# Three transformer layers on eight cores: the maxima's transposes later, Pool's work in pieces, fillers and transfers in another order

**Trace summary.** One profiled execution on the slowest core, in us unless ns is written; L12 is line 12 of the kernel. 1 busy time (PEld: TensorE's weight loads), 2 busy tenths in 40 slices (PEclk: granted clock), 3 DMA queues, 4 the chain that ended last, 5 costly groups with the idle time before them and its releaser, 6 DMA issues. The chain is left out here.

```text
span 1385.8 us, 20141 instructions; the slowest of 8 cores (1361.9 to 1385.8 us)
## 1 busy us (share of the span) xinstructions
PE 1178.0 (85%) x7385; PEld 765.7 (55%) x7385; DVE 826.0 (60%) x1993; ACT 638.9 (46%) x1006; POOL 227.1 (16%) x165
## 2 busy tenths in 40 slices
PE   5995889889997789797997788989999759888985
PEld 3453643434434679696987664444533438765444
DVE  6887858676743664747345557766585273545524
ACT  3333446565674233242434525666656424354463
POOL 1000210102002162415001001010100040057012
PEclk9999989999998699898998888989899879898597
DMA  7730111120203222200000020202020310013210
GB/s 173 172 113 1 35 31 45 38 57 5 57 1 112 87 80 83 90 1 0 1 1 1 3 59 5 57 6 57 5 57 1 121 47 22 1 41 82 70 59 9
DMA packets 20934, 65.28 MB, mean 47 GB/s; under 512 B 6952, under 2 KB 11032, under 8 KB 18916
## 3 DMA queue, kind: packets, MB, share of 16 engines
q1 hardware_dynamic: 18208, 59.56, 15.0%
q0 software_dynamic: 2304, 3.54, 1.1%
q10 hardware_dynamic: 324, 0.89, 0.3%
HBM read 42.55 MB, written 0.33 MB: 31 GB/s over the span
## 5 line engine op out<-in xcount | busy, mean ns | idle before, releaser
L1097 DVE TENSOR_REDUCE n_stats<-a_psM 128x1 f32<-128x512 f32 x520 | 330.6, 685 | 124.3 <-PE a_psM L1228 97.2
L957 ACT ACTIVATE a_shared<-a_psS 128x1024 f32<-128x1024 f32 (+1 forms) x320 | 285.6, 940 | 184.6 <-PE a_psS L1254 183.9
L1743 DVE TENSOR_TENSOR g_gl<-g_g,g_gh 128x512 fp32r<-128x512 f32 (+1 forms) x99 | 87.1, 882 | 183.8 <-ACT g_g L1711 183.5
L1228 PE MATMUL a_psM<-a_kh,a_qz 64*128 64x512 f32 x468 | 174.1, 493 | 15.5 <-DVE n_stats L1097 5.0
L1268 PE MATMUL a_psO<-a_shared,a_v 128*32 128x512 f32 (+1 forms) x1280 | 172.5, 614 | 0.8 <-ACT a_shared L957 0.7
L1254 PE MATMUL a_psS<-a_qr,a_kr 55*128 55x512 f32 (+1 forms) x640 | 157.9, 439 | 6.1 <-ACT a_shared L957 3.2
L1228 PEld LDWEIGHTS a_psM<-a_kh,a_qz 64*128 64x128 f32 x468 | 72.3, 196 | 154.8 <-DVE n_stats L1097 121.4
L1254 PEld LDWEIGHTS a_psS<-a_qr,a_kr 55*128 55x128 f32 x640 | 87.1, 208 | 40.2 <-ACT a_shared L957 24.5
L1710 ACT ACTIVATE g_gh<-g_psU,f_b1e 128x512 fp32r<-128x512 f32 (+1 forms) x63 | 41.6, 661 | 119.4 <-PE g_psU L1772 119.3
L1787 PE MATMUL g_psA<-f_W2H,g_gh 128*128 128x288 f32 x234 | 71.6, 306 | 13.3 <-DVE g_gl L1743 8.5
L1787 PE MATMUL g_psA<-f_W2L,g_gh 128*128 128x288 f32 x234 | 71.1, 304 | 0.0
(11 more groups left out here) (323 smaller groups left out, 2295.1 us busy)
## 6 DMA issues: line engine op xcount, KB each, us to landing
r_wc<-in_w_cond SPq DMA_DIRECT2D x6, 1741.5 KB
f_raw<-in_w SPq DMA_DIRECT2D x5, 1728.0 KB, 8.6
f_raw<-in_w SPq DMA_DIRECT2D x6, 1296.0 KB, 11.0
room<-in_wqkv SPq DMA_DIRECT2D x3, 2304.0 KB, 9.4
a_qr<-a_qh SPq DMA_DIRECT2D x64, 72.0 KB
a_kr<-a_kh SPq DMA_DIRECT2D x56, 72.0 KB
a_qz<-a_qh SPq DMA_DIRECT2D x64, 36.0 KB
a_qr<-a_ql SPq DMA_DIRECT2D x32, 72.0 KB
```

Of the source, the lines that this page charges most:

```text
L957: act.activation(probs[kt % 2][:, 2 * pr:2 * pr + 2, :], psS[:, 2 * pr:2 * pr + 2, 0:QW], ACT.Exp, scale=SCALE).then_inc(ex, 1)
L1097: r = dve.tensor_reduce(mx[:, h * TPW + t, c:c + 1], ps, AX, ALU.max)
L1228: r = pe.matmul(ps, qz[n % 2][rows, h % 2, t * P:(t + 1) * P], kh[unit % 2][rows, keys], start=True, stop=True)
L1743: dve.tensor_tensor(gl[:, g % GS, :], g32[:, g % GS, :], gh[:, g % GS, :].bitcast(F32), ALU.subtract).then_inc(glow, 1)
```

**Timings so far.**

| what | value |
|---|---|
| time, median of 3 runs | 1385.4 us |
| the profiled execution: time, span of its slowest core | 1387.52 us, 1385.8 us |
| spans of the eight cores | 1361.9 to 1385.8 us |
| granted TensorE clock, mean of a core | 0.895 to 0.911 of full speed |
| TensorE busy (matmuls) | 1178.0 us, 85% |
| VectorE busy | 826.0 us, 60% |
| ScalarE busy | 638.9 us, 46% |
| Pool busy | 227.1 us, 16%, 165 instructions |

**Computes.**

```python
x = rotate(x, cond)                                   # x + ((z R) - z) U^T
# layer 0
h = modulate(ln(x), shift, scale)
q, k, v = heads(h @ w_qkv + b_qkv)
attn = softmax(einsum("bhqd,bhkd->bhqk", q, k) * hd ** -0.5)
x = x + g_msa * (heads_joined(attn @ v) @ w_proj + b_proj)
xf = modulate(ln(x), shift, scale)
cw = gates of the two largest of xf @ w_gate, else 0   # 4 experts
hmid = gelu(einsum("tc,ech->eth", xf, w1) + b1)        # hidden size 1152
x = x + g_mlp * einsum("te,etc->tc", cw, einsum("eth,ehc->etc", hmid, w2) + b2)
# layers 1 and 2: the same attention (layer 1 with layernorm of q and k), one MLP each
```

**Change tried.** The transposes of the maxima are taken out of the even sequence of a part's tasks and inserted one step later, as the third task of that step; in the openings, the first one follows some other tasks. Stacked queries, the next half's lone queries and the stacked keys are transferred in another order. The zeroing of the lone queries' buffers on Pool follows the ones of the stacked keys and waits for the normalised tokens. The bias rows are made later in layers 1 and 2. Matmuls that write to an unused bank ("keep_clock") are spread over the beginnings of the attention stages; the twenty at their start become 9 or 18. Pool's copies and subtractions of the weights are cut into pieces of 288 columns, with the same signals at the end of the last piece.

```diff
@@ -620,13 +620,14 @@
             opening += [("xT", 0, (c, f)) for f in range(FT)] + [("xlow", 0, c)]
         cut = len(self.tiles)
         ahead = 6 if norm else TPB
+        maxima, turn = self.maxima(0)[:-1], self.maxima(0)[-1:]
         if norm:
-            opening += [("bcen", 0, 0)] + p[0][0:cut:2] + p[0][1:cut:2] + values[0:1] + p[0][cut:cut + 2] + values[1:2] + p[0][cut + 2:]
-            opening += self.merge(self.maxima(0), self.merge(p[1][:cut], values[2:ahead])) + p[1][cut:cut + 2]
+            opening += [("bcen", 0, 0)] + p[0][0:cut:2] + p[0][1:cut:2] + p[0][cut:cut + 2] + values[0:1] + p[0][cut + 2:]
+            opening += self.merge(maxima, self.merge(p[1][:cut], values[1:5])) + values[5:6] + turn + p[1][cut:cut + 2]
         elif self.few:
-            opening += p[0] + p[1] + values[:5] + self.merge(self.maxima(0), p[2] + values[5:6]) + values[6:] + p[3]
+            opening += p[0] + p[1] + values[:5] + self.merge(maxima, p[2] + values[5:6]) + values[6:7] + turn + values[7:] + p[3]
         else:
-            opening += p[0][0::2] + p[0][1::2] + self.merge(self.maxima(0), values[:6] + p[1][:2]) + values[6:]
+            opening += p[0][0::2] + p[0][1::2] + self.merge(maxima, values[:6] + p[1][:2]) + values[6:7] + turn + values[7:]
         lead = 5 if self.few else 3
         beside = [[] for _ in range(self.parts * TPB)]
         for t, value in enumerate(values[ahead:]):
@@ -647,13 +648,18 @@
                 else:
                     at = start - 1 if i < 1 else start + (TPB - lead) * i // len(p[n])
                 (beside[at] if at >= 0 else opening).append(t)
-        shift = [[] for _ in range(self.parts * TPB)]
+        shift, turns = [[] for _ in range(self.parts * TPB)], []
         for g in range(1, self.parts):
             seq = self.maxima(g)
             for i, t in enumerate(seq):
                 ahead = lead if g > 1 else 1
                 at = (g - 1) * TPB - ahead + (TPB - lead + ahead) * i // len(seq)
-                (shift[at] if at >= 0 else opening).append(t)
+                if t[0] == "turn":
+                    turns.append((at + 1, t))
+                else:
+                    (shift[at] if at >= 0 else opening).append(t)
+        for at, t in turns:
+            shift[at].insert(min(2, len(shift[at])), t)
         for g in range(self.parts):
             for kind, at in (("sums", (g + 1) * TPB + 1), ("outs", (g + 1) * TPB + 2)):
                 beside += [[] for _ in range(at + 1 - len(beside))]
@@ -912,8 +918,10 @@
                 for n in range(1, QUADS):
                     alone(2 * n)
                     maxima(2 * n - 1)
-                    rows(n)
+                    stack_free(sp, n)
+                    stack_queries(sp, n)
                     alone(2 * n + 1)
+                    stack_keys(sp, n)
                     maxima(2 * n)
                     if n == 1:
                         next_weights()
@@ -921,11 +929,15 @@
 
         @block.gpsimd
         def _(pool):
-            for z in qz:
-                pool.memset(f(z[:, :, :]), 0.0).then_inc(zeros_ok, 1)
             for n in range(QUADS):
+                if n == 0 and prepared:
+                    pool.wait_ge(xn_ok, CPB)
                 for i in (range(STACKS) if n == 0 else ()) if norm else range(n, min(n + 1, STACKS)):
                     pool.memset(f(kr[i][:, :, :]), 1.0).then_inc(ones_ok, 1)
+                if n == 0 and qz:
+                    pool.wait_ge(xn_ok, CPB)
+                    for z in qz:
+                        pool.memset(f(z[:, :, :]), 0.0).then_inc(zeros_ok, 1)
                 for j, (kind, c, w) in enumerate(TILES_QK):
                     i = tile_of(n, j)
                     wait_high(pool, n, j)
@@ -1129,11 +1141,14 @@
             for c in range(CPB):
                 normalise(c)
             low_weights(dve, w_lo, 0)
-            bias_rows()
+            if prepared:
+                bias_rows()
 
             for a, task in enumerate(plan.opening):
                 if a == CPB * (FT + 1) + int(norm):
                     low_weights(dve, wv_lo, 2)
+                    if not prepared:
+                        bias_rows()
                 serve(task)
                 if task[0:3] == ("xlow", 0, 0):
                     low_weights(dve, w_lo, 1, 3)
@@ -1187,6 +1202,8 @@
                 elif kind == "qk":
                     kd, c, w = TILES_QK[e]
                     if n == 0:
+                        if e == 0:
+                            keep_clock(5 if prepared else 8)
                         after(pe, "xlow", 0, c)
                         pe.wait_ge(w_lo, 3 if kd == "q" else 6)
                     cols, at = slice(column(n, e) * P, (column(n, e) + 1) * P), slice(c * CH, c * CH + w)
@@ -1203,6 +1220,8 @@
                     split_product(ps, terms + [(X8[:, at], W8[:, cols])], last=False)
                     r = pe.matmul(ps, one, bv, start=False, stop=True)
                 elif kind == "var":
+                    if n == 0:
+                        keep_clock(4)
                     after(pe, "qk", n, NT - 1)
                     for j in range(NT):
                         for t in range(TPC):
@@ -1215,6 +1234,8 @@
                     unit, half = divmod(n, HALVES)
                     h, t, c = max_tile(e)
                     tokens, keys = slice(half * QW + t * P, half * QW + (t + 1) * P), slice(c * CH, (c + 1) * CH)
+                    if n == 0 and e == 0:
+                        keep_clock(14 if norm else 4)
                     if few:
                         if e == 0:
                             wait_stacked(pe, unit)
@@ -1270,7 +1291,7 @@
                 r.then_inc(pv, 1)
 
 
-            keep_clock(20)
+            keep_clock(9 if prepared else 18)
             for task in plan.opening:
                 fill(task)
             for pr in range(2):
@@ -1444,21 +1465,31 @@
                           ALU.mult).then_inc(self.gated, 1)
 
 
+CUTS = [slice(c, c + C) for c in range(0, FF, C)]
+
+
 def low_up(pool, ff, e, slot):
 
     W1H, W1L, W18 = slot[0:3]
-    pool.tensor_tensor(W1L[:, :, :], ff.raw1[:, 0:2, :], W1H[:, :, :].bitcast(F32), ALU.subtract).then_inc(ff.h_ok, 1)
+    for f in range(2):
+        for cols in CUTS:
+            r = pool.tensor_tensor(W1L[:, f, cols], ff.raw1[:, f, cols], W1H[:, f, cols].bitcast(F32), ALU.subtract)
+    r.then_inc(ff.h_ok, 1)
     for n, b in enumerate((1, 3)):
         pool.wait_ge(ff.h_ok, 4 * e + 2 + n)
         rows = slice(32 * b, 32 * b + 32)
-        pool.tensor_tensor(W18[rows, :], ff.raw1[rows, 2, :], W18[rows, :].bitcast(F32), ALU.subtract).then_inc(ff.h_ok, 1)
+        for cols in CUTS:
+            r = pool.tensor_tensor(W18[rows, cols], ff.raw1[rows, 2, cols], W18[rows, cols].bitcast(F32), ALU.subtract)
+        r.then_inc(ff.h_ok, 1)
     pool.wait_ge(ff.h_ok, 4 * e + 4)
 
 
 def low_down(pool, ff, e, slot):
     W2H, W2L = slot[3:5]
     pool.wait_ge(ff.h2_ok, e + 1)
-    pool.tensor_tensor(W2L[:, :, :], ff.raw2[:, :, :], W2H[:, :, :].bitcast(F32), ALU.subtract).then_inc(ff.split, 1)
+    for kt in range(KT):
+        r = pool.tensor_tensor(W2L[:, kt, :], ff.raw2[:, kt, :], W2H[:, kt, :].bitcast(F32), ALU.subtract)
+    r.then_inc(ff.split, 1)
 
 
 def project_and_prepare(nc, d, k, l, x, oT, ff, early):
@@ -1688,9 +1719,14 @@
                 pool.wait_ge(raw_in, 32 * e)
                 pool.wait_ge(dn, DN0 + M * (e - 1))
                 pool.tensor_copy(b1e[p][:, :], b1[:, e, :])
-                pool.tensor_copy(W1H[p][:, :, :], raw1[:, 0:2, :])
-                pool.tensor_copy(W18[p][:, :], raw1[:, 2, :]).then_inc(h_ok, 1)
-                pool.tensor_copy(W2H[p][:, :, :], raw2[:, :, :]).then_inc(ff.h2_ok, 1)
+                for cols in CUTS:
+                    for f in range(2):
+                        pool.tensor_copy(W1H[p][:, f, cols], raw1[:, f, cols])
+                    r = pool.tensor_copy(W18[p][:, cols], raw1[:, 2, cols])
+                r.then_inc(h_ok, 1)
+                for kt in range(KT):
+                    r = pool.tensor_copy(W2H[p][:, kt, :], raw2[:, kt, :])
+                r.then_inc(ff.h2_ok, 1)
                 pool.wait_ge(h_ok, 4 * e + 1)
                 low_up(pool, ff, e, slots[p])
                 low_down(pool, ff, e, slots[p])
```

**After the run.** The kernel now needs 5.2% less time.

| | before | after |
|---|---|---|
| median of four runs each | 1417.97 us | 1329.83 us |
| ratio, 95% interval | | 0.9484 [0.9432, 0.9537] |
| span of the slowest core, profiled execution | 1385.8 us | 1308.1 us |
| mean of the eight cores' spans | 1372.1 us | 1304.5 us |
| mean granted clock of a core | 0.895 to 0.911 | 0.928 to 0.935 |

Both medians mix undisturbed runs with runs in which a die ran at a lower clock; the ratio uses the undisturbed ones alone (1309.89 to 1317.84 us after), and puts the change at about 71 us (0.0516 of 1384.9 us).

The account below looks back on a forecast made before the run. TensorE was taken to bound the kernel, its waits paid in full. Gains of 16 (experts), 6 (projections), 17 (transposes) and 4 us (fillers, transfers), less 4 us for more Pool instructions, made 39 us: 1346 us, range 1318 to 1373.

Parts of the forecast that it names:

- the largest term: Pool's long subtractions in the experts hold VectorE and stall TensorE; cutting them into pieces was to give 16 us.
- The term of the experts: Experts' stage: late differences idle TensorE and lower its clock; shorter Pool instructions were to give back 16 us.
- the first boundary: Expert's end at 560 to 630 us: 131 matmuls against 209 in 35 us, a loss of 13 us.
- The maxima's transposes: Attention: 23.0 us in 19 waits, at most 2.2 us; delaying them 0.6 of a 4.4 us tile gives 17 us.
- the way to no gain: Splits end some 3 us later per expert and stage, maxima come too late; time stays about 1385 us.
- Fillers and transfers: Clock-keeping matmuls and transfer order: 4 us, since they mostly fill time in which TensorE waits anyway.
- The projections: Projection stages, where Pool splits weights too: six waits for normalised tokens, 24.3 us, were to give 6 us.
- The cost of more Pool instructions: Weight splits: more and shorter Pool instructions end them later, a loss of 4 us.

Follow-up runs that it names:

- the longer pieces: Changed kernel with Pool's weight pieces lengthened: rows of 1152 columns, second weights in two parts, instead of 288 columns; 1344.37 us, ratio 0.9734 to the kernel before.

**Why the sum was too small: the held VectorE cost twice what was counted.**

The kernel became about 71 us faster (ratio 0.9484), where 39 us were forecast. The forecast was 1346 us, with a range from 1318 us up. By the ratio the changed kernel is at about 1313 us (1306 to 1321 by the interval), at the range's lower end; that the median of the runs, 1329.83 us, lies well inside the range is luck. The direction and the main cause were right; the largest term was half its size.

**The main cause is Pool's work in pieces.** With the pieces alone in the kernel before, the time fell from 1383.82 to 1343.17 us (ratio 0.9711 [0.9686, 0.9736]), 40 of the 71 us. An addition of VectorE beside a whole Pool subtraction of 5.77 us took 5.82 us, with pieces of 288 columns at most 0.95 us, and 2.83 us with pieces of 1152 columns or more. TensorE's waits for the low part that VectorE makes behind it were 18.6 us with whole instructions, 13.5 us with the longer pieces and 2.8 us with the short pieces alone. The stage of the experts was 278.1 us with whole instructions, 267.9 us with the longer pieces and 244.1 to 246.8 us with short ones: the loss grows with the length of a Pool instruction.

The Trainium skill, in "SBUF — State Buffer", section "Who interferes with whom", says that a VectorE instruction with two SBUF inputs contends with a GpSimd instruction that reads SBUF, that the one issued second is blocked until the first is done, and that a tensor_reduce on trn2 never contends. In this the trace agrees: 5.82 us for the addition, which began 0.27 us after Pool's 5.77 us, and 1.95 us for a reduction beside Pool and without it.

**The term of the experts was mis-sized: 16 us were counted, 31.5 us came** (278.1 to 246.6 us with the pieces alone). The profile before held the larger number. It can be counted in matmuls: a stretch of 35 us without a disturbance has 209 of them, and that of 560 to 595 us, at an expert's end, had 131. These stretches of the kernel before lack matmuls too (length, busy and instructions of PE, PEld, DVE, ACT, POOL, granted clock, DMA):

```profile
490.00:525.00 35.00, 30.23 (x168) 27.16 (x167) 23.17 (x17) 11.33 (x18) 23.68 (x8) 0.93 0.22 86
525.00:560.00 35.00, 33.18 (x194) 29.50 (x192) 18.83 (x21) 13.98 (x22) 12.92 (x6) 1.00 0.05 21
...
630.00:665.00 35.00, 27.92 (x138) 24.48 (x137) 23.08 (x23) 8.89 (x14) 13.14 (x4) 0.85 0.00 0
```

The stretches from 560 and from 630 us lack 149 together, that is 25 us, and the two from 490 us another 56, so 34 us in all. The forecast had 13 us for the first boundary, named a second like it, and then counted 16 us without a row to rest on. Waits of TensorE for the low part, 18.6 us before, understate the loss, because the clock falls with a stall. Over the stage TensorE was idle for 30.8 us before and for 8.4 us with the pieces alone, in the mean of the cores. The remaining 9 us of the gain is busy time, as the stage's time at a granted clock of 0.50, the lower of the two levels, fell from 36.2 to 8.1 us. On the slowest core before, five spells at that clock, of 3.4 to 10.2 us, each began within a TensorE wait of 3.3 to 6.2 us or at most 0.4 us behind it. With the pieces alone no such wait and no such spell is left, but for the two ends of the stage.

**The maxima's transposes came out at the size counted, in part by luck.** 17 us were counted, from waits of 23.0 us, and the delay was reckoned by the tiles of the loops. With the old order of tasks put back into the changed kernel, loops and openings lengthen by 18.2 us, but 10.6 of them in the openings, whose waits were 6.3 us, and only 7.6 in the loops, whose waits were 16.8 us. Each opening held one wait of 2.0 to 2.2 us before, and 0.4 us is left of each; its time at the lower clock grows too with the old order (9.9, 27.3 and 10.7 us against 8.8, 21.9 and 6.9 us). The old order also moves other tasks of the openings, so it is not shown that the transposes make all of the 10.6 us. In the loops most of the waiting only changed its name. On the slowest cores the loops' waits for the transposes fell by 12.4 us (16.8 to 4.4), while those for the maxima's reductions grew by 6.0 us (4.6 to 10.6) in the first two loops and 3.9 us for the maxima's transfer were new there. In layer 1 the wait for the projection's scaled weights behind the loop grew from 8.1 to 11.4 us besides. That the later transposes would deliver the maxima late was named as the way to no gain; it happened, for 3.9 us. A tile of the loops was taken as 4.4 us; 64 tiles in 222.5 and in 252.5 us make 3.5 and 3.9 us. No wait for a transpose in the loops was longer than 1.1 us, so this changes nothing.

**Fillers and transfers were counted at 4 us.** With the fillers as before the openings are 5.6 us longer in the mean of the cores, nearly all of it in layers 1 and 2. The order of the transfers, the later zeroing and the later bias rows were not tried by themselves. The pieces, the order of tasks and the fillers make 38.2, 18.2 and 5.6 us of the 67.6 us by which the mean core became faster. 5.6 us are not assigned, 2.5 of them in the experts' stage, which ran 23.6 us at a granted clock of 0.81 with the pieces alone and none in the changed kernel. By stage the largest rest is in the first loop: of its 5.5 us the pieces alone gave 0.4, the order of tasks 1.5 and the fillers nothing. Which part gave the other 3.6 us stays open.

**The projections gave 7.4 us for 6 counted, and the length of Pool's instructions is why.** Their lengths follow the pieces (7.5 us shorter with the pieces alone, 7.7 us longer again with the longer ones). In the first projection the scaling that makes the normalised tokens took 2.29 and 2.48 us beside Pool instead of 0.43 us, and TensorE waited 6.2 us for the tokens:

```profile
447.64 2.48 DVE L1345 TENSOR_SCALAR p_xn<-x,p_mv,p_rstd 128x288 f32<-128x288 f32 x1
```

In the changed kernel it took at most 0.79 us there, and the wait is 4.2 us. So additions of two tensors are not the only VectorE instructions that Pool holds. The six waits fell only from 24.3 to 19.5 us, as others stayed: one at the end of layer 1's projection, where Pool is through with its splits, went from 5.5 to 6.2 us.

**The cost of more Pool instructions was counted at 4 us and is smaller.** It shows in the last feed-forward part, 24.7 us before and 27.0 us with the pieces alone, so 2.3 us; TensorE's wait for the low part there grew from 1.5 us before to 3.0 us in the changed kernel.

**The slowest core was left out.** Before, it was 13.7 us above the mean of the eight; after, 3.6 us. The profiled span of the slowest core therefore fell by 77.7 us, and the mean by 67.6 us. Of those 13.7 us, 6.7 lie in its last loop, 67.7 us where the mean was 61.0: it ran 40.3 us of it at a granted clock of 0.50, the other cores 14.4 to 22.3 us. What set that off was not settled.

**What to carry to other kernels.**

Where a VectorE instruction takes many times its usual duration, look for a Pool instruction that ends with it; cutting Pool's work into pieces about as short as VectorE's own instructions gave 40 of 1384 us here. A further piece cost Pool 0.14 us where a subtraction of 5.15 us became eight pieces in 6.12 us; over the experts' stage Pool's busy time rose from 75.4 us in 26 instructions to 109.0 us in 150. Pieces of half the old length won only about a third of that stage's loss back. Size such a loss by comparing matmul counts of a disturbed and an undisturbed stretch, since TensorE's listed waits leave out the clock that falls with them; count every disturbed stretch, and don't discount the result without a row. Moving a task out of one wait is worth what the next wait in line leaves: read that one before counting the whole.

**What was not expected of the hardware.**

With short pieces Pool and VectorE take turns: with Pool busy for 33.41 of 35 us VectorE still worked 27.57 us, at about twice its usual duration for an addition (0.95 us for 0.46), and TensorE lost nothing that shows (34.84 us busy). A first subtraction of 2304 columns took Pool 5.15 us whole and 6.12 us in eight pieces.
